# Selection in batches of 16 units, with a ring of 12 product slots

### What is the reference?

```python
e = jnp.stack([tbl_0[ids[:, 0]], ..., tbl_31[ids[:, 31]]], axis=1)      # 2048 x 32 x 64, float32
# for each of the 496 pairs (j, i) of fields:  z = sum over h, e of  p[e] * kernel[h, pair, e] * q[h]
z = jnp.einsum('bne,hne,bnh->bn', e[:, ROW_IDX], kernel, e[:, COL_IDX])
h = jnp.concatenate([z, dense_ctx], axis=1)                             # 2048 x 512
h = jnp.maximum(h @ W_top1 + b_top1, 0.0)
h = jnp.maximum(h @ W_top2 + b_top2, 0.0)
y = h @ W_top3
```

### What does the change do?

A batch holds up to 16 units (about 8 events) where it held 8 (about 4). The first 56 units of a chunk go in batches of 16, 16, 16 and 8, and each 64 after them in four of 16, so a chunk has 16 batches in place of 31. The ring `prod` has 12 slots in place of 8. `XR`, `LAG` and the matmuls themselves stay, and each strip still gets its units in the same order.

```diff
--- before.py
+++ after.py
@@ -25,7 +25,7 @@
 LAST = NCH - 1
 
 
-XR, PR, SLOTS, RR = 3, 8, 20, 6
+XR, PR, SLOTS, RR = 3, 12, 20, 6
 
 
 class Event:
@@ -57,11 +57,18 @@
 
 CTX_UNITS = CTX // 2
 UNITS = [(n, o) for n, ev in enumerate(EVENTS) for o in range(ev.width)]
-BATCH = 8
-NBATCH = len(UNITS) // BATCH
-assert NBATCH * BATCH == len(UNITS) and len(UNITS) + CTX_UNITS == 64 * NZ
-BATCH_END = [UNITS[BATCH * k + BATCH - 1][0] for k in range(NBATCH)]
-BATCH_OF = {n: max(u // BATCH for u, (x, _) in enumerate(UNITS) if x == n) for n in range(NE)}
+assert len(UNITS) + CTX_UNITS == 64 * NZ
+
+BATCHES = []
+for _z in range(NZ):
+    _u = max(0, 64 * _z - CTX_UNITS)
+    while _u < 64 * (_z + 1) - CTX_UNITS:
+        _n = min(16, 64 * (_z + 1) - CTX_UNITS - _u)
+        BATCHES.append(range(_u, _u + _n))
+        _u += _n
+NBATCH = len(BATCHES)
+BATCH_END = [UNITS[units[-1]][0] for units in BATCHES]
+BATCH_OF = {n: max(k for k, units in enumerate(BATCHES) for u in units if UNITS[u][0] == n) for n in range(NE)}
 LAG = 3
 
 
@@ -71,7 +78,7 @@
     return at // 64, at % 4, 2 * (at % 64 // 4)
 
 
-Z_END = [max(u // BATCH for u in range(len(UNITS)) if z_place(u)[0] == z) for z in range(NZ)]
+Z_END = [max(k for k, units in enumerate(BATCHES) if z_place(units[0])[0] == z) for z in range(NZ)]
 SELECT_AT = {}
 for _k in range(NBATCH):
     SELECT_AT.setdefault(BATCH_END[_k] + LAG, []).append(_k)
@@ -322,18 +329,18 @@
             def select(c, k):
                 n = CHUNKS[c][1]
                 pe.wait_ge(mult_done, NE * c + BATCH_END[k] + 1)
-                z = z_place(BATCH * k)[0]
+                z = z_place(BATCHES[k][0])[0]
                 first = k == (Z_END[z - 1] + 1 if z else 0)
                 if first and NZ * c + z:
                     pe.wait_ge(z_kept, NZ * c + z)
                 final = k == Z_END[z]
-                for i in range(BATCH):
-                    e, o = UNITS[BATCH * k + i]
-                    _, strip, row = z_place(BATCH * k + i)
+                for u in BATCHES[k]:
+                    e, o = UNITS[u]
+                    _, strip, row = z_place(u)
                     done = nc.tensor.matmul(
                         zacc[32 * strip:32 * strip + 32, 0:n], sel[:, 32 - row:64 - row],
                         prod[:, (NE * c + e) % PR, o, 0:n],
-                        start=first and i < 4, stop=final and i >= BATCH - 4)
+                        start=first and u - BATCHES[k][0] < 4, stop=final and u > BATCHES[k][-1] - 4)
                 done.then_inc(selected, 1)
 
             def prepare(c, m):
```

### What did one profiled run look like?

How to read it: one execution, slowest core, us unless ns; L and a number is a source line. 1 busy time by engine, 2 the same in 40 slices (tenths; PEclk the granted TensorE clock), 3 DMA queues, 4 the chain that set the end, 5 groups by cost and what they waited for, 6 DMA issues and landing times.

```text
span 912.2 us, 10994 instructions
## 1 busy us (share of the span) xinstructions
PE 856.3 (94%) x4496; PEld 290.6 (32%) x4496; DVE 602.2 (66%) x544; ACT 66.8 (7%) x109; POOL 483.5 (53%) x516
## 2 busy tenths in 40 slices
PE   0169999999999999999999999999999999999999
PEld 0023333333333333333333333333333333333333
DVE  0037787888764478878774377888775458788860
ACT  0000000000011100000001100000110110000002
POOL 6777777777777554434777645433777742000000
PEclk9979999999999999999999999999999999999999
DMA  8511111111111101000111100000111100000000
GB/s 286 203 26 27 29 27 27 28 27 27 27 27 27 21 18 19 14 14 17 27 28 27 24 20 18 18 13 12 26 27 28 26 16 10 1 1 1 1 1 1
DMA packets 21817, 27.71 MB, mean 30 GB/s; under 512 B 11204, under 2 KB 11716, under 8 KB 21640
## 3 DMA queue, kind: packets, MB, share of 16 engines
q0 software_dynamic: 16384, 16.81, 9.5%
q1 hardware_dynamic: 5384, 10.20, 3.1%
HBM read 26.97 MB, written 0.01 MB: 30 GB/s over the span
## 4 chain that ended last, share of the span: by engine, by line
PE 92%; POOL 5%; issue 2%; DMA 1%; ACT 0%; DVEq 0%; DVE 0%
PE tile L312 49%; PE zacc L333 25%; POOL rows L166 5%; PE misc L359 5%; PE misc L345 4%; PE tile L317 3%; PE misc L364 2%; PE tile L405 1%; PE tile L414 1%; PE tile L314 1%; PE misc L368 1%; PE tile L409 0%; DMA rows<-in_tbl,ids_sb 0%; DMA ids_sb<-in_ids 0%; PE misc L421 0%
## 5 line engine op out<-in xcount | busy, mean ns | idle before, releaser
L285 DVE TENSOR_TENSOR prod<-tile,emb 128x1024 f32<-128x1024 f32 x480 | 559.8, 1217 | 273.0 <-PE tile L314 270.3
L166 POOL DMA_INDIRECT rows<-in_tbl,ids_sb x512 | 483.3, 944 | 275.4 <-issue 150.2
L314 PE MATMUL tile<-emb,kern 64*128 64x512 f32 x960 | 470.8, 617 | 0.0
L312 PE MATMUL tile<-emb,kern 64*128 64x512 f32 x960 | 470.7, 617 | 0.0
L312 PEld LDWEIGHTS tile<-emb,kern 64*128 64x128 f32 x960 | 162.9, 187 | 266.9 <-issue 148.0
L333 PE MATMUL zacc<-prod,sel 128*32 128x512 f32 x1984 | 238.5, 598 | 1.7 <-DVE prod L290 1.7
L314 PEld LDWEIGHTS tile<-emb,kern 64*128 64x128 f32 x960 | 162.9, 187 | 0.0
L333 PEld LDWEIGHTS zacc<-prod,sel 128*32 128x32 f32 x1984 | 51.8, 109 | 170.9 <-issue 84.0
L345 PE MATMUL misc<-ident,rows 128*128 128x128 f32 x256 | 44.6, 300 | 50.0 <-DMA rows<-in_tbl,ids_sb 50.0
L222 ACT COPY emb<-misc 128x512 f32<-128x512 f32 x64 | 37.5, 585 | 564.5 <-PE misc L345 564.5
L345 PEld LDWEIGHTS misc<-ident,rows 128*128 128x128 f32 x256 | 28.6, 148 | 98.8 <-issue 94.3
(11 more groups left out here) (20 smaller groups left out, 57.2 us busy)
## 6 DMA issues: line engine op xcount, KB each, us to landing
rows<-in_tbl,ids_sb POOLq DMA_INDIRECT x512
w_sb<-in_w SPq DMA_DIRECT2D x1, 1024.0 KB, 19.7
kern<-in_kmat SPq DMA_DIRECT2D x1, 992.0 KB, 17.9
kern<-in_kmat SPq DMA_DIRECT2D x1, 896.0 KB, 15.9
kern<-in_kmat SPq DMA_DIRECT2D x1, 864.0 KB, 13.9
kern<-in_kmat SPq DMA_DIRECT2D x1, 768.0 KB, 11.7
kern<-in_kmat SPq DMA_DIRECT2D x1, 736.0 KB, 10.0
kern<-in_kmat SPq DMA_DIRECT2D x1, 640.0 KB, 8.6
```

What stands on the lines that cost most here:

```text
L166: pool.indirect_dma_start(rows[:, p % RR, n, f, :], None, tables[field], bass.IndirectOffsetOnAxis(ap=ids_sb[:, t, field:field + 1], axis= ...
L285: nc.vector.tensor_tensor(prod[:, s, :, 0:n], tile[:, :, 0:n], q.to_broadcast([128, 2, n]), ALU.mult).then_inc(mult_done, 1)
L312: nc.tensor.matmul(tile[:, 0, 0:n], kern[0:D, ev.col:ev.col + 2 * D], p[0:D], start=True, stop=True)
L314: nc.tensor.matmul(tile[:, 1, 0:n], kern[D:2 * D, ev.col:ev.col + 2 * D], p[D:2 * D], start=True, stop=True).then_inc(tile_done, 1)
```

### How long did it take before?

| | |
|---|---|
| time, median of 3 runs | 913.19 us (912.91 to 913.84) |
| profiled execution: its own time, its span | 914.0 us, 912.2 us |
| TensorE matmul (PE) busy | 856.3 us, 94% of the span, 4496 instructions |
| VectorE (DVE) busy | 602.2 us, 66%, 544 instructions |
| GpSimd (POOL), ScalarE (ACT) busy | 483.5 us (53%), 66.8 us (7%) |
| chain that ended last, by engine | PE 92%, POOL 5%, issue 2%, DMA 1% |
| the same by line | bilinear L312 49%, selection L333 25% |
| mean granted TensorE clock | 0.993 of full speed |

### What did the forecast say?

The prediction took TensorE to bound the kernel, with VectorE pacing it in runs beyond four events. 913.2 us less 19 us of saved turns plus 32 us of added stalls gave 926 us, range 916 to 935 us.

### Did it help?

Slower: a run takes 1.7% more time than it did.

The changed kernel took 928.26 us (median of 4 runs, 927.39 to 930.34) against 913.05 us of the kernel before beside it. The ratio is 1.0169, with a 95% interval of 1.0149 to 1.0188: 15.2 us slower. In a profiled execution the changed kernel took 928.99 us, with a span of 927.2 us, against 914.0 us and 912.2 us before.

What follows compares the result with a forecast made beforehand.

Steps and rivals of the forecast that it cites:

- TensorE bounds the kernel where the change acts: Whole kernel: TensorE busy 94% of the span, VectorE idle 273 us, nearly all of it waiting for TensorE.
- Saved turns: Array shape changes between events and selections: 60 of 124 dropped, about 0.35 us a cycle, counted as 19 us gained.
- Stalls: TensorE paced by VectorE from a run's fifth event: some 9 us per chunk, 38 us in all.
- those of the kernel before: Stalls that runs of five events already cause in the unchanged kernel: some 6 us.
- VectorE's release of a matmul: Between VectorE's multiply and the matmul waiting for it: another 0.28 us needed.
- A run of eight: Eight unbroken events: about 0.3 us stall for each beyond four, 1.2 us, more than the 0.35 us saved.
- The added stalls: Longer runs of events: 38 us of stalls against some 6 us already there, entered in the sum as 32 us.
- the three terms: Saved turns 19 us, stalls 38 us in all, stalls already in the kernel before some 6 us.
- prepares and perceptron steps give VectorE time: Inside runs: a prepare gives back about 0.7 us; perceptron steps hide the stalls of the first 28 events.
- 12 slots cause no wait of weight: Product ring: no wait of weight, since a batch covers at most ten events.
- The other side: VectorE catches up better at prepares and perceptron steps, added stalls only 11 us, about 905 us; faster given 0.07.

### Why was the prediction right in direction and size?

The main cause, shown: TensorE bounds this kernel, but only because selections and prepares interrupt its bilinear events often enough for VectorE to catch up. An event costs TensorE 0.86 us and VectorE 1.14 us, with three PSUM tiles between them. Batches of 16 units make runs (events with nothing between them on TensorE) of up to eight events where the kernel before had at most five, mostly four or fewer. From the sixth event on TensorE ran at VectorE's pace, 1.13 to 1.14 us an event in the trace. With VectorE's multiply cut to half of its elements (1214 to 691 ns) the changed kernel dropped from 928.3 to 896.4 us, so these stalls cost 31.9 us (in some executions up to 1.7 us of it by the granted clock, see the last section); the same cut took only 1.5 us off the kernel before, 913.3 to 911.8 us. Added stalls are thus 31.9 - 1.5 = 30.4 us. What larger batches save, a change of the array between the shape of the events and that of the selections (a turn) for each batch dropped, is 911.8 - 896.4 = 15.4 us net. The difference of the two, 15.0 us, is by its making that of the two full kernels in these runs (928.3 - 913.3), so it is no second check; the evidence is the sign that turned, and the spacing in the traces. The part of the three tiles is read from the program and the waits; no run changed their number.

In the point by point below, a chunk's four copies of finished sums from `zacc` to `zs`, z0 to z3, are the milestones.

- That TensorE bounds the kernel where the change acts held: 91% of the chain after, 92% before.
- Saved turns, put at 19 us, were 15.4 us. This term was mis-sized. In the stretch from z0 to z1, with the multiply halved, four dropped batches gave 47.87 - 46.51 = 1.36 us, 0.34 us each, as read from the old cycle. But the three dropped between z3 and the next z0 gave only 0.41 us together; by the program two of them stood at an event with a perceptron step, where the array is turned anyway. The stretch from the start to the first z0 even became longer, by 0.5 us with the full multiply and by 2.0 us with the halved one (110.39 against 108.40). TensorE waits there for gathered rows for some 50 us (52.9 us in the changed kernel, 50.0 us before). At the prepare near 75 us the changed kernel waited 1.48 us for rows; the kernel before didn't wait there, and by its program had already selected eight units that the changed kernel still had ahead. So work put off past such a wait has a price that the prediction left out; no run separates it. The Trainium skill, TensorEngine Tiling (Array Packing), section Tiling Modes, says that a change of tiling mode drains TensorE. The trace agrees as far as that each change costs time: a cycle of 12 steps of 0.43 us took 5.49 us, some 0.34 us more than its steps.
- Stalls, put at 38 us in all, were 31.9 us; those of the kernel before, put at 6 us, were 1.5 us. One figure behind both was too large: VectorE's release of a matmul, put at 0.28 us after its multiply. In the row it was read from, the matmul merely stood 0.43 us behind the one before it. Reckoned in the same way, the fifth event of the changed kernel started 881.55 - (879.15 + 2 x 1.14) = 0.12 us after the multiply that it waited for, and lost 0.97 - 0.86 = 0.11 us where 0.3 us was put in; the later ones lost 0.27 to 0.28 us each. By the program the kernel before has no run of more than five events, which fits its small loss; the counts were not done again with this figure. A run of eight, put at 1.2 us of stall, showed 1.05 us.
- The added stalls were 30.4 us where the prediction had 32. That 926 us stood so near 928.3 us is in part luck: the three terms were off by 3.6, 6.1 and 4.5 us, and two of these misses cancelled in the difference but for 1.6 us.
- That prepares and perceptron steps give VectorE time held, and is visible: from z3 to the next z0 the changed kernel took 68.7 us with the full multiply and with the halved one, so there was no stall left in that stretch at all. In the last chunk from z2 to z3, where one prepare and the selections are all that interrupts the events, full and halved differ by 49.12 - 43.49 = 5.6 us, 1.7 us of it the clock of the last section.
- That 12 slots cause no wait of weight held: with 12 slots and the old batches the kernel took 913.32 us against 913.29 us, and the list of waits of the changed kernel has none in which VectorE waited for a selection.
- The other side, that VectorE would catch up well enough at the interruptions for the dropped turns to win at about 905 us, did not come: from z0 to z1 and from z1 to z2 each chunk became 1.3 to 1.6 us longer. With batches of 12 units the loss was 10.3 us, so a smaller step in the same direction loses too.

One thing the prediction did not have is in the tail, 1.7 us in the profiled execution; it is the last section.

### What carries over to other kernels?

Merging small interruptions of the bounding engine saves its turns, but the interruptions may be what keeps a second, slower-per-item engine off the critical path. Before merging, compare the per-item times of the two engines (0.86 and 1.14 us here) and the buffers between them: the difference, times the items in a run beyond what the buffers absorb, is what a longer run costs. The share of busy time (66% for VectorE) doesn't show it; shortening the second engine's operation in both kernels does, as it separates the net saving (15.4 us) from the stalls (30.4 us) in two runs.

### What did the runs show that was not expected?

A short wait cost twice. After the last event both kernels wait for VectorE's last multiply and then select. TensorE's timeline there, of the kernel before and then of the changed one:

```profile
885.43 1.92 PE L333 MATMUL zacc<-prod,sel 128*32 128x512 f32 x16 [1.66 <-DVE prod L290]
887.28 10.57 PE L405 MATMUL tile<-zs,w_sb 128*128 128x512 f32 x24
```

```profile
897.01 5.34 PE L340 MATMUL zacc<-prod,sel 128*32 128x512 f32 x32 [2.61 <-DVE prod L297]
902.27 10.57 PE L412 MATMUL tile<-zs,w_sb 128*128 128x512 f32 x24
```

The kernel before had waited 1.66 us, and its 16 instructions took 887.28 - 885.43 = 1.85 us. The changed one had waited 2.61 us, and its 32 took 902.27 - 897.01 = 5.26 us, where the same 32, with the turn after them, took 877.90 - 874.33 = 3.57 us two selections earlier. The windows of that stretch show the granted clock (PEclk):

```profile
core 0: us, PE busy (x) PEld busy (x) DVE busy (x) ACT busy (x) POOL busy (x), PEclk, DMA share, GB/s
892.00:897.00 5.00, 2.36 (x10) 0.60 (x9) 4.81 (x6) 0.00 (x0) 0.00 (x0) 1.00 0.00 0
897.00:899.50 2.50, 2.49 (x20) 0.85 (x24) 0.00 (x0) 0.00 (x0) 0.00 (x0) 0.71 0.00 0
899.50:902.30 2.80, 2.80 (x21) 0.71 (x13) 0.00 (x0) 0.00 (x0) 0.00 (x0) 0.65 0.00 0
902.30:910.00 7.70, 7.70 (x21) 3.50 (x19) 0.00 (x0) 0.58 (x1) 0.00 (x0) 1.00 0.01 2
```

The granted clock is 1.00, then 0.71 and 0.65 in the two windows of the selection, then 1.00 again; such a mean is a mix of the two levels, 1.2 and 2.4 GHz. TensorE had idled 2.61 us just before it fell. The loss is 5.26 - 3.57 = 1.7 us of this execution's 15.0 us. The kernel with batches of 12 idled 2.52 us there and its last 32 took 5.27 us, at 0.68; both kernels with the halved multiply idled 1.65 us and kept 1.00, as did the kernel before after its 1.66 us. The Trainium skill, TensorE: Matmul & The Clock Gate, Part 1, tells of an idle TensorE being throttled to half rate until activity releases it. The trace agrees in kind: half rate stood in the mix after the idle time, and 1.00 again from 902.30 us on. Whether the fall came in every execution of the changed kernel isn't known; the mean granted clock of its four runs was 0.991, 0.993, 0.993 and 0.991, and the two at 0.991 were the two slower (928.99 and 930.34 us against 927.39 and 927.53 us). Such a mean does not prove it: the execution with batches of 12 that shows the fall has 0.994.
